# Row maxima of two more heads in the first layer's last places, with short spans in pairs

**Trace summary.** One profiled execution on the slowest core, in us unless ns is written; L12 is line 12 of the kernel. 1 busy time (PEld: TensorE's weight loads), 2 busy tenths in 40 slices (PEclk: granted clock), 3 DMA queues, 4 the chain that ended last, 5 costly groups with the idle time before them and its releaser, 6 DMA issues.

```text
span 1386.7 us, 19573 instructions
## 1 busy us (share of the span) xinstructions
PE 1342.3 (97%) x7017; PEld 871.9 (63%) x7017; DVE 755.1 (54%) x1954; ACT 523.8 (38%) x992; POOL 287.3 (21%) x315
## 2 busy tenths in 40 slices
PE   4999999999999989999999999999899999999999
PEld 3788888888887643333333333334588888888887
DVE  5443534434356679888899989993532232322212
ACT  3322322122112135677777777776211111111111
POOL 1111142133134111333222112111011121111111
PEclk9999999999999989999999999999999999999999
DMA  5212104244014310443324352535770020200100
GB/s 178 91 38 72 61 23 118 87 188 141 1 48 118 61 38 13 68 70 52 52 53 70 49 153 47 72 102 166 208 263 0 0 91 1 83 9 0 61 1 30
DMA packets 95649, 103.28 MB, mean 74 GB/s; under 512 B 50641, under 2 KB 58833, under 8 KB 94785
## 3 DMA queue, kind: packets, MB, share of 16 engines
q1 hardware_dynamic: 92112, 101.68, 27.7%
q10 hardware_dynamic: 3440, 0.36, 0.2%
HBM read 67.08 MB, written 34.41 MB: 73 GB/s over the span
## 4 chain that ended last, share of the span: by engine, by line
PE 89%; DVE 4%; issue 2%; DMA 2%; ACT 1%; SPq 1%; ACTq 1%; POOLq 0%; DVEq 0%; POOL 0%
PE psum L1828 17%; PE psum L1180 17%; PE psum L1712 10%; PE psum L809 9%; PE psum L1156 9%; PE psum L1802 9%; PE psum L1691 8%; PE psum L463 4%; PE psum L1431 2%; PE psum L340 1%; DVE masked_scores L830 1%; PE psum L475 1%; PE psum L254 1%; DVE rowmax L824 1%; DMA recip_sb<-recips 1%
## 5 line engine op out<-in xcount | busy, mean ns | idle before, releaser
L1861 ACT ACTIVATE probs<-psum 128x512 f32<-128x512 f32 (+1 forms) x608 | 312.1, 582 | 127.9 <-PE psum L1691 125.7
L830 DVE CUSTOM_DVE_ANT_0 masked_scores<-psum,mask 128x128 bf16<-128x128 f32 (+3 forms) x512 | 233.3, 485 | 35.8 <-PE psum L809 32.4
L809 PE MATMUL psum<-k_stack,q_stack 96*128 96x512 bf16 (+3 forms) x768 | 233.9, 332 | 7.4 <-DVE rowmax L830 3.6
L1691 PE MATMUL psum<-q_stack,k_stack 98*128 98x512 bf16 (+1 forms) x608 | 220.4, 373 | 0.3 <-ACT probs L1861 0.3
L824 DVE TENSOR_REDUCE rowmax<-psum 128x1 f32<-128x512 f32 x256 | 176.1, 688 | 13.7 <-PE psum L809 10.3
L1712 PE MATMUL psum<-probs,v_ones 128*32 128x512 f32 (+3 forms) x1536 | 164.3, 500 | 0.4 <-POOL probs L1645 0.4
L809 PEld LDWEIGHTS psum<-k_stack,q_stack 96*128 96x128 bf16 x768 | 73.6, 98 | 128.8 <-DVE rowmax L830 37.0
L1645 POOL TENSOR_SCALAR_AFFINE_SELECT probs<-probs 128x512 f32<-128x512 f32 x128 | 82.1, 641 | 331.0 <-ACT probs L1861 306.3
L2033 DVE SCALAR_TENSOR_TENSOR ffn_hid<-ffn_hid,psum 128x512 f32<-128x512 f32 (+1 forms) x44 | 30.3, 688 | 187.6 <-ACT ffn_hid L1895 187.6
L1651 POOL TENSOR_TENSOR ffn_hidL<-ffn_hid,ffn_hidH 128x512 fp32r<-128x512 f32 (+1 forms) x44 | 56.9, 1293 | 343.6 <-ACT ffn_hidH L1901 343.6
L1691 PEld LDWEIGHTS psum<-q_stack,k_stack 98*128 98x128 bf16 x608 | 57.6, 98 | 98.7 <-ACT probs L1861 68.1
(11 more groups left out here) (157 smaller groups left out, 2576.6 us busy)
## 6 DMA issues: line engine op xcount, KB each, us to landing
q_stack<-q_parts SPq DMA_DIRECT2D x90, 128.0 KB, 4.5
q_parts<-parts SPq DMA_DIRECT2D x48, 128.0 KB, 1.8
ffn_x<-L_attn_x SPq DMA_DIRECT2D x4, 1024.0 KB, 6.1
ffn_res<-L_attn_x SPq DMA_DIRECT2D x4, 1024.0 KB, 7.9
x<-ffn_res SPq DMA_DIRECT2D x16, 256.0 KB, 2.1
context<-ctx_out SPq DMA_DIRECT2D x64, 64.0 KB, 2.5
o_res<-x SPq DMA_DIRECT2D x4, 1024.0 KB, 7.3
ctx_sb<-context SPq DMA_DIRECT2D x16, 256.0 KB, 7.4
```

Source lines behind the costliest of these rows:

```text
L809: self.nc.tensor.matmul(self.psum[:, bank, self.columns(g, n)], self.q[g % SLOTS][0:SROWS, hh, P * qt:P * qt + P], self.k[g % SLOTS][0:SRO ...
L830: self.nc.vector.tensor_tensor_reduce(out=self.unused[:, n % plan.SRING, 0:keys], in0=scores, in1=self.mask[:, BANK - keys:BANK], scale=1. ...
L1691: nc.tensor.matmul(st_tile(g, n), k[slot][0:MROWS, P * kt:P * kt + P], q[slot][0:MROWS, hh:hh + together, q0:q0 + w], start=True, stop=Tru ...
L1861: nc.scalar.activation(probs_tile(g, u)[:, hh:hh + together, 0:units[u][2]], st_tile(g, a), ACT.Exp, scale=DH ** -0.5).then_inc(st_free, 1)
```

**Timings so far.**

| | before |
|---|---|
| time, median of three runs | 1387.06 us (1386.12 to 1387.14) |
| the profiled execution: its own time, its span | 1388.67 us, 1386.7 us |
| busy share of the span: TensorE, VectorE, ScalarE, GpSimd | 97%, 54%, 38%, 21% |
| chain that ended last: TensorE, VectorE | 89%, 4% |
| VectorE busy, 435 to 486 us (the places with spans) | 33.65 of 51 us |
| VectorE busy, 505 to 545 us (attention's group 0) | 37.0 of 40 us |
| TensorE's granted clock, 505 to 515 us | 0.59 of full speed; 1.00 from 515 to 650 us |

**Reference program.**

```python
x = x + 0.5 * ffn(layernorm(x))          # 512 -> 1376 -> 512, silu(gate) * up, low-rank terms
x = x + attention(layernorm(x)) @ Wo.T   # 32 heads of width 16, 8 key heads, 4 query heads on each
x = x + 0.5 * ffn(layernorm(x))

# attention, for each of 2 x 8 groups of four heads that share keys and values
scores = einsum('bhgtd,bhkd->bhgtk', qg, k) / sqrt(16)
scores = where(causal, scores, finfo.min)
attn   = softmax(scores)                 # a row's maximum is taken off before exp
ctx    = einsum('bhgtk,bhkd->bhgtd', attn, v)
```

**Change tried.** The first layer now takes the maxima of group 0 and of the first 24 spans of group 1, 72 in 54 banks, three banks to a place, in places 15 to 32. In the banks short spans stand in pairs, and both products of a pair are issued behind each other. The turn of group 0's maxima moves from place 32 to place 29, ahead of that place's spans. Attention's group 0 keeps the last 24 spans of group 1 and the first 24 of group 2.

```diff
+        self.AHEAD = self.NS + self.HALF
+        banks = [(n, next(m for m in range(n, self.NS) if self.last_of[m])) for n in range(self.NS) if self.first_of[n]]
+        self.ahead_in = [(0, n, m) for n, m in banks] + [(1, n, m) for n, m in banks if m < self.HALF]
...
-        rows = [(1, n) for n in first] if g == 0 else []
-        rows += [(1, n) for n in second]
+        rows = [(1, n) for n in second]
...
-        scored = plan.NS * g + n + (1 if plan.last_of[n] or not g else 2)
+        scored = plan.NS * g + n + (1 if plan.last_of[n] else 2)
...
-    MAXIMA_FROM, MAXIMA_T_AT = 15, 32
+    MAXIMA_FROM, MAXIMA_T_AT = 15, 29
...
-        if t == NGROUP - 1 and MAXIMA_FROM <= at < MAXIMA_FROM + plan.NS / STEP:
+        if t == NGROUP - 1 and MAXIMA_FROM <= at < MAXIMA_FROM + len(plan.ahead_in) / STEP:
             n = STEP * int(at - MAXIMA_FROM)
-            return [("row_max", n + 2, 0)] if at % 1 else [("row_max", n, 0), ("row_max", n + 1, 0)]
+            turned = [("maxima_T", 0, 0)] if at == MAXIMA_T_AT else []
+            return [("row_max", n + 2, 0)] if at % 1 else turned + [("row_max", n, 0), ("row_max", n + 1, 0)]
...
             elif kind == "row_max":
-                maxima.row_max(pe, 0, a, bank)
+                g, first, last = plan.ahead_in[a]
+                for span in range(first, last + 1):
+                    maxima.row_max(pe, g, span, bank)
...
-                    maxima.reduce(dve, 0, a, bank)
-                    if a == plan.NS - 1:
+                    g, first, last = plan.ahead_in[a]
+                    for span in range(first, last + 1):
+                        maxima.reduce(dve, g, span, bank)
+                    if (g, last) == (0, plan.NS - 1):
                         maxima.cut(dve, 0, plan.NS)
```

More of the change, by code:

```diff
@@ L669, in place_maxima @@
         free = [(-self.SRING + n, self.SM + n) for n in range(self.SRING)]
-        released = self.NS
-        self.number = {(0, n): n for n in range(self.NS)}
+        released = self.AHEAD
+        self.number = {divmod(n, self.NS): n for n in range(self.AHEAD)}
         self.sm, self.after, held = {}, {}, {}
@@ L798, in key_rows, with columns @@
         self.nc.vector.memset(self.k[slot][SROWS:P, :], -1.0).then_inc(self.key_rows_ready, 1)
-    def columns(self, g, n):
-        first, keys = self.plan.offset[n] if g else 0, self.plan.spans[n][4]
-        return slice(first, first + keys)
+    def columns(self, n):
+        return slice(self.plan.offset[n], self.plan.offset[n] + self.plan.spans[n][4])
     def row_max(self, pe, g, n, bank):
@@ L808, in row_max @@
         self.wait_loaded(pe, g, n)
-        self.nc.tensor.matmul(self.psum[:, bank, self.columns(g, n)], self.q[g % SLOTS][0:SROWS, hh, P * qt:P * qt + P],
+        self.nc.tensor.matmul(self.psum[:, bank, self.columns(n)], self.q[g % SLOTS][0:SROWS, hh, P * qt:P * qt + P],
                               self.k[g % SLOTS][0:SROWS, k0:k0 + keys], start=True, stop=True).then_inc(self.sm_ps, 1)
@@ L815, in reduce @@
         column, _, _, k0, keys = plan.spans[n]
-        scores, to = self.psum[:, bank, self.columns(g, n)], self.rowmax[:, column:column + 1]
+        scores, to = self.psum[:, bank, self.columns(n)], self.rowmax[:, column:column + 1]
         if n == 0 and g:
@@ L950, in jobs @@
         return merge.slots.get(at, ())
-    MAXIMA_FROM, MAXIMA_T_AT = 15, 32
+    MAXIMA_FROM, MAXIMA_T_AT = 15, 29
     def uses_at(t, at):
-        if t == NGROUP - 1 and MAXIMA_FROM <= at < MAXIMA_FROM + plan.NS / STEP:
+        if t == NGROUP - 1 and MAXIMA_FROM <= at < MAXIMA_FROM + len(plan.ahead_in) / STEP:
             n = STEP * int(at - MAXIMA_FROM)
-            return [("row_max", n + 2, 0)] if at % 1 else [("row_max", n, 0), ("row_max", n + 1, 0)]
+            turned = [("maxima_T", 0, 0)] if at == MAXIMA_T_AT else []
+            return [("row_max", n + 2, 0)] if at % 1 else turned + [("row_max", n, 0), ("row_max", n + 1, 0)]
         if at % 1:
             return []
-        if (t, at) == (NGROUP - 1, MAXIMA_T_AT):
-            return [("maxima_T", 0, 0)]
         here = [("merge", n, 0) for n in jobs(t, at)]
@@ L981, in feed_forward_and_heads, with released_spans @@
             uses += [use for use in uses_at(t, at) if use[0] != "merge" or use[1] >= WeightMerge.EARLY]
+    def released_spans(n):
+        g, _, last = plan.ahead_in[n]
+        return plan.number[g, last] + 1
     def released(use):
@@ L987, in released @@
                 "x": (norm.low_done, TILES * a + b + 1), "x1": (norm1.low_done, TILES * a + b + 1),
-                "v": (heads.v_done, a + 1), "row_max": (maxima.sm_free, a + 1),
+                "v": (heads.v_done, a + 1), "row_max": (maxima.sm_free, released_spans(a)),
                 "maxima_T": (maxima.st_free, 1),
@@ L1679, in wait_st @@
                 else:
-                    pe.wait_ge(sm_free, NS)
+                    pe.wait_ge(sm_free, plan.AHEAD)
                     pe.wait_ge(st_free, 1)
```

**After the run.** The kernel needs nearly the same time, 0.23% less.

| | before | after |
|---|---|---|
| time, median | 1387.19 us (1385.98 to 1389.32, 16 runs) | 1384.24 us (1381.92 to 1385.52, 16 runs) |
| ratio | | 0.9977, 95% interval 0.9970 to 0.9984 |
| profiled execution: own time, span | 1388.67 us, 1386.7 us | 1384.42 us, 1382.4 us |
| first span's product to first score | 434.31 to 499.52: 65.21 us | 434.02 to 505.11: 71.09 us |
| first score to the copy of group 2's turned maxima | 499.52 to 571.34: 71.82 us | 505.11 to 566.61: 61.50 us |

The kernel is 0.23% faster, about 3 us. The two stretches are the whole of the difference: ahead of 434 us and behind group 2's copy the two traces run alike within a microsecond. The first stretch, the end of the first layer, pays 5.9 us; the second, attention's groups 0 and 1, gives back 10.3 us. The stretches of the profiled pair differ by 4.4 us and its spans by 4.3 us, somewhat more than the medians.

The account below looks back on a forecast made before the run. TensorE was taken to bound the kernel, VectorE pacing it for a while where work leaves. About 9 us gained in attention against about 8 us paid in the first layer gave about 1 us faster: 1386.0 us, in 1379.5 to 1391.0.

Parts of the forecast that it names:

- The gain in attention: Attention's group 0 gets shorter, from 49.5 us to about 40.5 us: a gain of about 9 us.
- the stall behind the residuals and the low clock after it: In attention's group 0, the first stall and the low clock following it stay after the change, some 6 us.
- The two lengths: Attention's group 0 was put at 49.5 us before the change and about 40.5 us after it.
- 1 us of products: Products of attention's group 0 that lag into group 1, about 1 us taken off group 0's length after.
- The terms given for the 40.5 us: Group 0 after: 30 us, less about 1 lagging, plus 5 of norm transposes and value projection, some 6 of stall and clock.
- The price in the first layer: Its last token group pays about 8 us: about 6.5 us in chunks and about 1.6 us of stall at the turn.
- A chunk with twelve spans: In the first layer, twelve spans in nine banks take 11.0 us, against 10.1 us with nine spans.
- a bank of 512 columns: In the first layer's chunks, 512 columns cost TensorE 0.24 us.
- the wait for VectorE's release: In each first-layer chunk, VectorE, behind the gating, releases one of the two banks about 0.5 us late.
- Six chunks: First layer: six twelve-span chunks, against five and a third and a remainder of 8.4 us per chunk, about 6.5 us more.
- the turn of the first maxima: First layer: the second span after group 0's transpose awaits its bank, copied by ScalarE after a cast, about 1.6 us stall.
- The way to slower: First-layer stalls grow, above all by the transpose, and the granted clock falls there: about 1391 us; chance of slower 0.25.

**Why the prediction was right in direction and short in size.**

What was forecast: about 1 us faster, 1386.0 us in a range of 1379.5 to 1391.0, called no measurable change. Measured: 1384.24 us, 0.23% faster (interval 0.16 to 0.30%). The range held it; that the change would not be measurable did not hold, though 0.38 was given to a faster kernel.

**The main cause.** Attention's first group was paced by VectorE, which had 72 row maxima to take there and the norm's work besides, and was busy for 37.0 of 40 us. With 24 of them taken in the first layer, where VectorE was busy for 33.65 of 51 us, the stretch from attention's first score to the copy of group 2's maxima took 61.50 instead of 70.65 us, the latter in a kernel that shares banks but moves nothing and misses as much TensorE clock. Of these 9.15 us, 4.0 us are the products of the moved spans, TensorE's own work, which the first layer has to do in their place; the other 5.2 us are waits that went. The first layer paid 5.92 us: the same 4.0 us, 1.09 us of stall at the turn of group 0's maxima, and some 0.8 us of other waits. That leaves 3.2 us. That VectorE sets the pace is shown from the other side: the changed kernel with 24 further reductions in that group, and not one product more, took 72.01 us there and 1395.48 us in all, and of the 10.5 us more at most 3.4 are clock.

**The gain in attention** was forecast at about 9 us, from group 0's length less the work that stays. The profiled pair shows 10.3 us, of which up to 1.7 us is clock that happened to be missing in the one trace and not in the other; at equal clock it is 9.15 us. The 6 us put for the stall behind the residuals and the low clock after it held: 2.45 us and 3.4 us. The two lengths did not hold. Group 0, from its first score product to group 1's, was put at 49.5 us before and 40.5 us after, and took 45.47 us (499.52 to 544.99) and 35.63 us (505.11 to 540.74). Both were 4 to 5 us too high, and the errors cancel in the difference, which is luck. A part of it shows: 1 us of products was to lag into group 1, and group 1 took 32.95 and 32.48 us, some 3 us more than a later group's 29.9. The terms given for the 40.5 us (30 less 1, plus 5, plus 6) also add up to 40.0.

**The price in the first layer** is the step that failed: about 8 us were forecast, 5.9 us were paid. A chunk with twelve spans was put at 11.0 us and takes 10.73 us, as a bank of 512 columns costs TensorE 0.22 us and not 0.24, nine times in a chunk, and as the wait for VectorE's release is 0.33 us and not 0.5. The wait was 0.16 us in the chunk before, so about half of it is new. Six chunks at 0.27 us are 1.6 us of the 2.2 us too much. The other term is the turn of the first maxima, put at 1.6 us of stall: the mechanism, that ScalarE copies behind a cast, is what the trace shows, at 1.09 us, 0.5 us less; with the turn one place later the stall was gone and the stretch 1.08 us shorter.

**The way to slower** was that the stall at the turn grows and brings the low clock into the first layer. It did not: the granted clock is 1.00 from 435 to 505 us. Stalls of 1.67 and 0.73 us that end at 439.58 and 443.97 us passed without it too; only the one of 2.45 us, in attention, was followed by it. The Trainium skill, "TensorE: Matmul & The Clock Gate", Part 1, says that the array has a half rate for idle times and a full rate for busy ones; the 0.50 granted from 510 to 515 us, behind that stall, agrees.

**What the pairs are for.** Short spans that share banks, with nothing moved, changed nothing (1387.54 us against 1387.40). With a bank for each span the move still gained (1385.31 us), with the first layer 1.3 us longer.

**What to carry to other kernels.**

Work that only changes places costs the bounding engine the same in either place, here 4.0 us of TensorE's products; what is won or lost is waits, here 5.2 us in the one stretch and 1.9 us in the other. So look at the engine that paces the short stretch, however low its busy share over the whole span is (54% here), and price the receiving stretch by the products' own time and the waits that the trace of before shows there. When a shared bank is released by an engine with a queue of its own, look at what stands ahead of the release in that queue: one place of difference was worth a microsecond here.

**What was not expected of the hardware.**

The low clock behind stalls of the same size differs in length: 5.1 us of clock were missing in the trace of before and 3.4 us in that of the kernel that only shares banks, although both have a stall of 2.86 us and the same attention work. It differs between executions of one kernel too: the mean granted clock of the kernel before lay between 0.991 and 0.995 in 22 runs. Such a trace difference has to come off before stages are compared. Of a kernel's start the Trainium skill, "TensorE: Matmul & The Clock Gate", Part 1, says that the number of products at half rate differs between runs of one kernel; here the difference is in the middle of the kernel. Not all missing clock costs time: with the norm's statistics spread between the maxima 5.2 us were missing, and 1.8 us of them fell into a wait of 3.60 us, in which TensorE idled at 0.50.
